# A four-layer decoder on one core: scatters past a stage border, two quantised normalisations by groups, and a down product in units of two chunks

**Trace summary.** The page is one execution under the profiler, slowest core; times in us unless marked ns, Lnnn a source line. Parts: engine busy times, 40 slices in busy tenths (PEclk is TensorE's granted clock), DMA queues, the critical chain, the costliest instruction groups (busy, mean ns, idle before and its releaser), DMA issues. The chain is left out here.

```text
span 2338.1 us, 42849 instructions
## 1 busy us (share of the span) xinstructions
PE 1946.6 (83%) x11785; PEld 1304.0 (56%) x11798; DVE 1386.7 (59%) x3460; ACT 1037.9 (44%) x2747; POOL 734.1 (31%) x727
## 2 busy tenths in 40 slices
PE   4999999997999899938899999689665688988455
PEld 2666666664555566625666667445423457777233
DVE  3665655564777344426444434559788447777587
ACT  2545454553222221102344444367587227666265
POOL 2333333231000004434455556423100136566210
PEclk9999999998999988859999999899867889899687
DMA  9960000000000001142677776300100111111100
GB/s 308 276 180 0 0 0 0 0 1 1 0 0 0 1 6 64 57 140 100 148 173 164 162 168 97 86 1 1 57 0 1 60 26 33 36 30 38 30 17 20
DMA packets 144004, 145.06 MB, mean 62 GB/s; under 512 B 49216, under 2 KB 133408, under 8 KB 143136
## 3 DMA queue, kind: packets, MB, share of 16 engines
q1 hardware_dynamic: 120864, 113.81, 17.2%
q0 software_dynamic: 23040, 30.01, 7.3%
HBM read 137.12 MB, written 66.44 MB: 87 GB/s over the span
## 5 line engine op out<-in xcount | busy, mean ns | idle before, releaser
L1471 POOL DMA_INDIRECT expert_sums<-moe_rows_in,moe_to x128 | 198.0, 1547 | 155.8 <-DMA expert_sums<-moe_rows_in,moe_to 86.1
L1542 PE MATMUL moe_gate<-moe_places,moe_xt 128*128 x512 | 175.8, 466 | 2.8 <-issue 1.9
L1729 DVE COPY moe_ht_e<-moe_turned 128x256 f32<-128x256 f32 x128 | 54.3, 425 | 195.6 <-PE moe_turned L1550 195.6
L529 ACT ACTIVATE ga_prob<-ga_score,ga_neg_max 128x128 f32<-128x128 f32 x256 | 99.5, 390 | 154.1 <-DVE ga_neg_max L438 154.1
L2811 POOL TENSOR_TENSOR wa_low<-wa_low,wa_top 128x512 f32<-128x512 f32 x128 | 133.3, 1041 | 101.3 <-DVE wa_top L3012 99.9
L251 POOL TENSOR_TENSOR ga_q_inv<-ga_q_sum,half 128x4 f32<-128x4 f32 x64 | 64.5, 1008 | 312.2 <-DVE ga_q_sum L421 312.2
L979 POOL DMA_INDIRECT slot_x<-early x96 | 94.2, 981 | 127.1 <-issue 69.1
L3009 DVE SCALAR_TENSOR_TENSOR wa_low<-wa_score,early 128x512 f32<-128x512 f32 x128 | 87.7, 685 | 63.6 <-PE wa_score L2850 61.0
L347 PE MATMUL ga_summed<-ga_wo,ga_out_t 128*128 128x256 f32 x512 | 122.6, 383 | 0.7 <-ACT ga_out_t L537 0.7
L285 PE MATMUL ga_proj<-early,ga_xt 128*128 128x512 f32 x256 | 122.2, 600 | 0.0
L347 PEld LDWEIGHTS ga_summed<-ga_wo,ga_out_t 128*128 128x128 f32 x512 | 98.2, 192 | 40.6 <-issue 29.2
(11 more groups left out here) (452 smaller groups left out, 4912.0 us busy)
## 6 DMA issues: line engine op xcount, KB each, us to landing
moe_places<-in_L_ffn_packed SPq DMA_DIRECT2D x128, 608.0 KB
slot_x<-zeros SPq DMA_DIRECT2D x24, 1076.0 KB, 16.8
moe_rows_in<-slot_x SPq DMA_DIRECT2D x128, 134.5 KB, 2.7
wa_v<-v_ctx SPq DMA_DIRECT2D x16, 180.0 KB, 3.1
x<-in_x SPq DMA_DIRECT2D x1, 2048.0 KB, 8.5
ctxt<-in_ctx_t SPq DMA_DIRECT2D x1, 2048.0 KB, 13.0
early<-in_L_xattn_Wq SPq DMA_DIRECT2D x1, 2048.0 KB, 17.0
ga_wo<-in_L_xattn_Wo SPq DMA_DIRECT2D x1, 2048.0 KB, 18.8
```

The lines of the kernel that those rows point to most:

```text
L529: last = act.activation(prob[:, n % 2, part], score[:, n % 2, part], ACT.Exp, bias=neg_max[:, n % 2, h:h + 1], accum_out=total[:, n % 2, h ...
L1471: pool.indirect_dma_start(out=mem.sums[j % SUMS], out_offset=bass.IndirectOffsetOnAxis(ap=to[:, j:j + 1], axis=0), in_=y[:, j, :], in_offs ...
L1542: last = pe.matmul(both[j % 2][:, 0:2 * FE], xt[:, j % 2, c, :], packed[:, place, c * 2 * FE:(c + 1) * 2 * FE].rearrange("p a n -> p (a n) ...
```

**Timings so far.**

| engine | busy, us | share of the span |
|---|---|---|
| TensorE matmul | 1946.6 | 83% |
| VectorE | 1386.7 | 59% |
| ScalarE | 1037.9 | 44% |
| GpSimd | 734.1 | 31% |

**Task.**

```python
x = x + _L1_xattn_ref(_layernorm(x), ...)            # linear attention
x = x + _L1_ffn_ref(_layernorm(x), ...)              # MoE: 32 experts, top 6, capacity, plus a shared expert
x = x + _L2_xattn_ref(_layernorm(x), cond, ...)      # q from int8-rounded rows and weights, softmax attention
x = x + _L2_ffn_ref(_layernorm(x), ...)              # gated gelu, fp8 operands, hidden 1024
x = x + _L3_xattn_ref(_layernorm(x), ...)            # windowed attention, 32 heads
x = x + _L3_ffn_ref(_layernorm(x), ...)              # ternary weights, int8-rounded rows, silu gate, hidden 1024

def _qdq(x):                                         # layer 2: rows rounded by their own largest value
    s = jnp.maximum(jnp.max(jnp.abs(x), axis=-1, keepdims=True) / 127.0, 1e-08)
    return jnp.clip(jnp.round(x / s), -127.0, 127.0) * s

ff_gate = _qdot(x, w_gating[0])                      # layer 2 FFN, _qdot rounds both operands to float8
activations = jax.nn.gelu(ff_gate) * _qdot(x, w_gating[1])
outputs = _qdot(activations, w_linear)
```

**Change tried.** It has four parts.

- Router: the scatters of the last two tiles of the third group move from the linear attention to the MoE stage, and the root for the fourth group comes after all scatters of the attention.
- Cross attention: a class `RowsNorm` takes the normalisation and rounding by groups. Variance, root and shift of three groups, the norms of two and the rounding of one are now in the last part of the MoE stage.
- Gelu FFN: the down product is made after each unit of two chunks (16 matmuls), with the four tiles' sums open in four PSUM banks, and one copy per two banks at the end of a group.
- Ternary FFN: the stage ahead of it is gone. The variance of the first 12 tiles and the rounding of the first four are in the last batches of the window attention; the other groups are normalised, rounded and transposed inside the loop over tiles, one group ahead.

```diff
+EARLY_ROWS = (GROUPS - 1) * GROUP - 2
...
-                for g in range(G - 1):
-                    for t in range(g * TG, (g + 1) * TG):
-                        if t == g * TG + 1:
-                            router.root(pool, g + 1)
-                        router.scatter(pool, t)
+                for t in range(EARLY_ROWS):
+                    if t % TG == 1 and t // TG < G - 2:
+                        router.root(pool, t // TG + 1)
+                    router.scatter(pool, t)
+                router.root(pool, G - 1)
 
...
-                for t in range(LASTG * GROUP, B):
+                for t in range(EARLY_ROWS, B):
                     router.scatter(pool, t)
...
+                    if t % GROUP == GROUP - 1 and t < B - 1:
+                        norm.root(pool, t // GROUP, t - GROUP + 1, t + 1)
...
+                        if n >= 2:
+                            for t in range((n - 2) * GROUP + 2 * m, (n - 2) * GROUP + 2 * m + 2):
+                                norm.norm(act, t, n - 2)
...
-                    dve.bn_stats(mem.stats[:, t, :], row)
+                    dve.bn_stats(mem.stats[:, t, :], row).then_inc(stat.sem, 1)
+                    if t % GROUP == GROUP - 1:
+                        g = t // GROUP
+                        dve.wait_ge(stat.sem, stat.at(t))
+                        if g < GROUPS - 1:
+                            norm.variance(dve, t - GROUP + 1, t + 1)
+                        if g >= 1:
+                            norm.shifts(dve, g - 1, (g - 1) * GROUP, g * GROUP)
+                        if g == 2:
+                            norm.scales(dve, 0)
+                            norm.lift(dve, 0)
+                norm.round(dve, 0)
 
...
+class RowsNorm:
+    def __init__(self, nc, ctx, name, mem, sb, rows, out, values):
+        self.mem, self.rows, self.out, self.values = mem, rows, out, values
+        self.mean, self.diff, self.var, self.rstd, self.shift, self.top, self.scale = (
+            sb(f"{name}_{x}", [P, B]) for x in ("mean", "diff", "var", "rstd", "shift", "top", "scale"))
...
+    def then(self, dve, ins):
+        ins.then_inc(self.step.sem, 1)
+        self.done += 1
+        dve.wait_ge(self.step.sem, self.done)
+    def variance(self, dve, a, b):
+        stats = self.mem.stats[:, a:b, :]
+        m, d, v = self.mean[:, a:b], self.diff[:, a:b], self.var[:, a:b]
+        dve.tensor_tensor(m, stats[:, :, 1], stats[:, :, 4], ALU.add)
+        dve.tensor_tensor(d, stats[:, :, 1], stats[:, :, 4], ALU.subtract)
+        self.then(dve, dve.tensor_tensor(v, stats[:, :, 2], stats[:, :, 5], ALU.add))
+        dve.tensor_tensor(d, d, d, ALU.mult)
+        self.then(dve, dve.tensor_scalar(v, v, 1.0 / H, LN_EPS, ALU.mult, ALU.add))
+        dve.scalar_tensor_tensor(v, d, 0.25, v, ALU.mult, ALU.add).then_inc(self.var_ready.sem, 1)
+    def root(self, pool, n, a, b):
+        pool.wait_ge(self.var_ready.sem, self.var_ready.at(n))
+        pool.tensor_tensor(self.rstd[:, a:b], self.var[:, a:b], self.mem.half[:, 0:b - a], ALU.pow).then_inc(self.rooted.sem, 1)
+    def shifts(self, dve, n, a, b):
+        dve.wait_ge(self.rooted.sem, self.rooted.at(n))
+        dve.scalar_tensor_tensor(self.shift[:, a:b], self.mean[:, a:b], -0.5, self.rstd[:, a:b], ALU.mult, ALU.mult).then_inc(self.shifted.sem, 1)
+    def norm(self, act, t, n):
+        act.wait_ge(self.shifted.sem, self.shifted.at(n))
+        act.activation(self.rows(t // GROUP)[:, t % GROUP, :], self.mem.x[:, t, :], ACT.Identity,
+                       bias=self.shift[:, t:t + 1], scale=self.rstd[:, t:t + 1]).then_inc(self.normed.sem, 1)
+    def scales(self, dve, g):
+        a, b = g * GROUP, (g + 1) * GROUP
+        step = self.mem.x_step[:, a:b]
+        dve.wait_ge(self.normed.sem, self.normed.at(b - 1))
+        self.then(dve, dve.tensor_reduce(self.top[:, a:b], self.rows(g), AX.X, ALU.max, apply_absolute_value=True))
+        if self.values:
+            self.then(dve, dve.tensor_scalar(step, self.top[:, a:b], 1.0 / 127.0, 1e-8, ALU.mult, ALU.max))
+        else:
+            self.then(dve, dve.tensor_scalar(step, self.top[:, a:b], 1e-5, 1.0 / 127.0, ALU.max, ALU.mult))
+        dve.reciprocal(self.scale[:, a:b], step).then_inc(self.scaled.sem, 1)
+    def lift(self, dve, g):
+        dve.wait_ge(self.scaled.sem, self.scaled.at(g))
+        for k in range(GROUP):
+            t, row = g * GROUP + k, self.rows(g)[:, k, :]
+            dve.tensor_scalar(row, row, self.scale[:, t:t + 1], ROUND, ALU.mult, ALU.add).then_inc(self.lifted.sem, 1)
+    def lift_beside(self, act, t, bias):
+        g, row = t // GROUP, self.rows(t // GROUP)[:, t % GROUP, :]
+        act.wait_ge(self.scaled.sem, self.scaled.at(g))
+        act.activation(row, row, ACT.Identity, bias=bias, scale=self.scale[:, t:t + 1]).then_inc(self.lifted.sem, 1)
+    def round(self, dve, g):
+        for k in range(GROUP):
+            t, row, out = g * GROUP + k, self.rows(g)[:, k, :], self.out(g)[:, k, :]
+            dve.wait_ge(self.lifted.sem, self.lifted.at(t))
+            if self.values:
+                ins = dve.tensor_scalar(out, row, ROUND, self.mem.x_step[:, t:t + 1], ALU.subtract, ALU.mult)
+            else:
+                ins = dve.tensor_scalar(out, row, ROUND, None, ALU.subtract)
+            ins.then_inc(self.rounded.sem, 1)
...
-                norm(0)
-                norm(1)
-                norm(2)
+                for t in range(2 * GROUP, 3 * GROUP):
+                    norm.norm(act, t, 2)
                 move_x(0)
-                norm(3)
+                for t in range(3 * GROUP, B):
+                    norm.norm(act, t, 3)
...
-                variance(0, GROUP)
-                variance(GROUP, B)
-                shifts(0, GROUP, 0)
-                shifts(GROUP, B, 1)
-                for g in range(G):
-                    scales(g)
-                    lift(g)
-                    if g >= 1:
-                        round_x(g - 1)
-                round_x(G - 1)
+                norm.variance(dve, (G - 1) * GROUP, B)
+                norm.scales(dve, 1)
+                norm.lift(dve, 1)
+                norm.shifts(dve, G - 1, (G - 1) * GROUP, B)
+                norm.round(dve, 1)
+                for g in range(2, G):
+                    norm.scales(dve, g)
+                    norm.lift(dve, g)
+                    norm.round(dve, g)
...
-        downs = [bank(f"downs{j}") for j in range(TG // 2)]
+        downs = [bank(f"downs{j}", 2) for j in range(TG // 2)]
...
-                def down(q):
-                    n = q * U + U - 1
+                def down(n):
+                    q, u = divmod(n, U)
                     pe.wait_ge(made.sem, made.at(n, 2))
                     pe.wait_ge(excess.sem, excess.at(n, 1))
-                    for k in range(TG // 2):
-                        if q >= 1:
-                            pe.wait_ge(y_moved.sem, y_moved.at(q - 1, k))
-                        for i in range(2):
-                            cols = slice((k * 2 + i) * P, (k * 2 + i + 1) * P)
-                            for f in range(FC):
-                                pe.matmul(downs[k][:, 0, i * H:(i + 1) * H], small[:, q % 2, f, cols], w.wd[:, f, :], start=(f == 0), stop=False)
-                            for f in range(FC):
-                                last = pe.matmul(downs[k][:, 0, i * H:(i + 1) * H], over[:, q % 2, f, cols], twice[:, f, :], start=False, stop=(f == FC - 1))
-                        last.then_inc(downed.sem, 1)
+                    if u == 0 and q >= 1:
+                        pe.wait_ge(y_moved.sem, y_moved.at(q - 1, TG // 2 - 1))
+                    for t in range(TG):
+                        out = downs[t // 2][:, t % 2, 0:H]
+                        cols = slice(t * P, (t + 1) * P)
+                        for f in range(u * UC, (u + 1) * UC):
+                            pe.matmul(out, small[:, q % 2, f, cols], w.wd[:, f, :], start=(f == 0), stop=False)
+                            last = pe.matmul(out, over[:, q % 2, f, cols], twice[:, f, :], start=False, stop=(f == FC - 1))
+                    last.then_inc(downed.sem, 1)
 
                 pe.wait_ge(doubled.sem, 1)
                 gate_of(0)
@@ -2450,9 +2382,10 @@
                     lin_of(n)
                     if n + 2 < N:
                         gate_of(n + 2)
-                    if n >= U and n % U == 2:
-                        down(n // U - 1)
-                down(G - 1)
+                    if n >= 2:
+                        down(n - 2)
+                down(N - 2)
+                down(N - 1)
 
             @block.scalar
...
                 def finish(q):
+                    act.wait_ge(downed.sem, downed.at(q * U + U - 1))
                     for k in range(TG // 2):
-                        act.wait_ge(downed.sem, downed.at(q, k))
                         if q >= 1:
                             act.wait_ge(added.sem, added.at(q - 1, 2 * k + 1))
```

(124 more changed lines are left out.)

78 lines of the change are left out of this document (25 added, 53 removed).

**Estimate beforehand.** In three of four stretches it took a hand-over between stages, not the work inside one, to end last. Savings of 21 + 8 + 14 + 14 = 57 us off 2347 gave about 2290 us, range 2275 to 2306.

**After the run.** Change in run time: -2.7%.

The changed kernel takes 2282.69 us, median of 4 runs (2274.27 to 2285.6), against 2346.4 us for the kernel before in the same series (4 runs, 2337.39 to 2347.43). The ratio is 0.9731, with a 95% interval of 0.9696 to 0.9766: faster by 63 us, with the interval's ends at (1 - 0.9766) x 2346 = 55 and (1 - 0.9696) x 2346 = 71 us. The forecast was 2290 us with a range of 2275 to 2306.

A forecast was written before the change was run, and what follows sets the result against it.

The forecast's parts named there:

- End of the linear attention: Linear attention to MoE: with the fourth group's root after six scatters instead of 18, VectorE sets the end, about 21 us off.
- That the moved scatters do not come back: MoE stage: the twelve postponed scatters (15 us) fit in the 21.25 us GpSimd later waits for its last slots.
- Start of the cross attention: Normalisation work moves under the end of MoE, lengthening VectorE's tail there by some 5 us; estimate 8 us off.
- Gelu FFN: Down products in units of 16 fit under the two other engines: 9 us inside, 5 us at the end, 14 off.
- The way to the other side: Clock stays at half: gelu unit's products 8 us against VectorE's 6, ternary loop and attention tail stretched; 2352 us; slower 0.01.
- Ahead of the ternary FFN: Between the attention's last statistics and the first product: only a transposition, a copy and a bias load stay, 22 us off.
- the term of 2 us: Window attention's last batches: twelve rows of variance and root and four of norm added there cost 2 us more.
- Inside the ternary loop: Four norms just fill ScalarE's 1.88 us waits; VectorE's reduction and rounding cost some 2 us per group, 6 us back.

**Why the prediction was right, and where a term was off.**

The main cause, outright: four places where an engine stood still at or near a hand-over were filled. With one part undone at a time, the kernel takes 20.8 us more (scatters and root at the linear attention's end), 14.5 us more (down product of the gelu FFN in one piece), 13.2 us more (last normalisation as a stage) and 4.9 us more (fourth normalisation at the start of the cross attention). That is 53.4 us of the 63.7 us between the medians of 2346.4 and 2282.69 us. The runs with a part undone belong to another series than the changed kernel's; counted as what each gains less on the kernel before in its own series (2343.99 us), the parts are worth 23.2, 16.9, 15.6 and 7.3 us, together 63.0. Each of these medians carries some 0.3% (7 us), so the distances inside the traces are the better measure: 23.6, 16.1, 23.6 - 9.5 = 14.1 and 8.7 us, together 62.5 us. The busy time of no engine changed by more than 13 us.

- End of the linear attention: forecast 21 us, measured 23.6. The reason was right: GpSimd ended last, at 1025.33, and VectorE 21.3 us earlier. With the scatters of all twelve tiles ahead of the border and only the root moved behind them, the stretch took 39.2 us, against 47.0 before and 23.4 in the changed kernel, so in this order the root's place is worth 7.8 us and the twelve scatters 15.8 us. Forecast was one sum for both. Of the 2.6 us more, 2.3 are the border: 6.6 us lay between GpSimd's last operation and the next stage before the change, 4.3 us between VectorE's last and the next stage after it. Why the second is shorter is not shown; with only the root moved VectorE ended last too (at 1024.6), and it was 5.0 us. GpSimd gives a scatter every 1.28 us (0.97 us and 0.30 of issue). The Trainium skill, "DMA: Bandwidth & Descriptors", section "SWDGE vs HWDGE vs iDMA", says that for a DMA issued from GpSimd its own cores compute the descriptors; the trace agrees in so far as each scatter shows 0.97 us of GpSimd's time.
- That the moved scatters do not come back: right. GpSimd's wait for the last slots went from 21.25 to 5.48 us, and with scatters and root put back it took 432.4 us against 431.1 from the MoE stage's first operation to the last expert's product.
- Start of the cross attention: forecast 8 us, measured 8.7. The forecast had VectorE's tail before the border grow by some 5 us and the start of the attention lose more: from the last expert's product to the next stage's first operation it took 38.5 us instead of 33.8, and from there to the first transposition 0.0 instead of 13.5. TensorE's idle time ahead of that transposition fell from 17.10 to 8.09 us. With this part undone it took 47.6 us again from the last expert's product to the transposition (38.5 with it).
- Gelu FFN: forecast 9 us inside and 5 us at the end, measured 10.0 and 6.1. The forecast read it from one wait of ScalarE behind 64 down products. (It called the product waited for a gate product; the row is the value product's, the second factor of the gated gelu.) ScalarE's wait there fell from 6.77 to 1.62 us (the longest is now 2.31), and all its waits for value products sum to 4.7 us where they were 14.8. The way to the other side that was named for this part, a clock that stays at half so that a unit's products outlast VectorE, did not come: the granted clock of the stage's first 40 us rose from 0.63 to 0.82, and in those 40 us it made no difference, as VectorE's 59 operations filled them at either. Behind the piece of 64 the clock did count, but less than the size: with the down product alone put back, 16 of the 64 ran at half clock, which cost 1.7 us beside a wait of 7.27 (an estimate from the times of eight matmuls, 1.91 and 1.84 against 1.04 us).
- Ahead of the ternary FFN: forecast 22 us off ahead of the loop and 2 us lost in the attention's last batches (its net of 14 us is 22 - 2 - 6). Measured: from the window attention's last statistics to the first gate product 3.5 us instead of 28.7, 25.2 us off. From VectorE's last scaling of scores in that attention to those statistics it took 18.6 us instead of 17.0, which looks like the loss that was forecast and is not: with this normalisation put back as a stage of its own it still took 18.5 us. So the normalisation cost 0.1 us there, and the term of 2 us came near by luck. What the runs show in its place is TensorE at half clock sooner: in that run, whose window attention has the code of the kernel before, four transpositions 1.9 us behind that last scaling took 1.11 us, and 0.66 before. Why it falls sooner stays open. Net 25.2 - 1.6 = 23.6.
- Inside the ternary loop: this step missed, in its size and above all in its cause. It read: ScalarE's wait of 1.88 us just takes four norms, and VectorE's reduction and rounding cost 2 us per group, 6 us in all. The loop became 9.5 us longer (101.9 to 111.4 us), and 8.5 us of that hung on the place of one copy of ScalarE's, which waits for TensorE. The copy of the next group's transposed rows stood ahead of the third tile's rounding, TensorE makes those transpositions behind the next tile's eight gate and value products, and ScalarE waited 3.31 us in the first group and 4.99 us in the last, where TensorE ran at half clock (its four gate products took 1.91 us instead of 1.03). With the copy issued behind that rounding and nothing else changed the loop took 102.9 us, with VectorE at 95.9 us of work and ScalarE at 77.9 us as before. VectorE's additions do lengthen the loop where the forecast put them, the first distance between scaled products of each group being 7.63 to 7.85 us against 6.45 to 6.46 with the normalisation as a stage, some 4 us in all. But elsewhere that loop wins part of it back: the kernel before has six distances of 7.3 us, the one with the stage put back five of 7.1 to 7.3, and the one with the late copy has one of 7.44. Net, the added work costs 1.0 us against the loop before the change and 2.0 us against the loop with that stage put back (100.9 us). The forecast looked at how much work each engine got and not at whom each new operation waits for. The Trainium skill, "Perfetto Trace Analysis", section "Tensor Engine Instruction (MATMUL, LD_WEIGHTS)", states that ScalarE and VectorE take their instructions strictly first in, first out; the trace agrees, since the scaled product, ready at 2173.34, started at 2175.32, right behind the copy.

That the total came out near the forecast is in part luck, as misses cancel. In the last FFN the way from the attention's statistics to the first gate product gave 3.2 us more than its term and the attention's end took 0.4 us less, while the loop took 3.5 us more: 14.1 us net against 14. The first border gave 2.6 us more, the gelu FFN 2.1 and the cross attention 0.7, so the four parts come to 62.5 us where 57 were forecast. Between the medians it is 63.7 us, 7 us beyond the forecast, which is as much as one kernel's medians carry.

**What to carry to other kernels.**

Where no engine is busy for more than nine tenths of a stretch, look at the borders first: which engine ends last there, and whether what it still does is needed before the border or could stand under a later wait of the same engine. A piece of work that is spread into small units must be small against the slack of the engine that waits behind it; 64 matmuls in one piece stalled two other engines for up to 7.3 us, 16 for at most 2.3. And when work is threaded into a loop, list for every new operation what it waits for and what stands behind it in its queue: one copy, issued one place too early, cost 8.5 us, and all the rest of the added work 1 to 2 us. And undo a part before its loss is believed: a loss of 1.6 us that fitted the forecast was still there with the part undone.

**What the runs showed that was not expected.**

- The same window attention took 249 to 261 us in the traces, in kernels that are alike there but for the normalisation in its last batches. From its first to its last scaling of scores: 259.8 us before, 259.3 after, 256.2 and 254.2 in two of the experiments, 258.6 to 260.9 in three, and 249.1 in the one with the router's part undone. TensorE's granted clock over the stretch was 0.92 before and after and 0.97 where it took 249.1. This is as much as the smaller two parts of the change are worth, and it is why the parts are judged here by distances and not by medians alone. Windows of that run and of the changed kernel:

```profile
1895.00:2144.00 249.00, 221.40 (x3700) 175.03 (x3698) 193.57 (x349) 175.73 (x326) 163.08 (x157) 0.97 0.17 33
```

```profile
1870.00:2129.00 259.00, 232.19 (x3696) 184.07 (x3696) 194.28 (x349) 177.35 (x326) 163.03 (x157) 0.92 0.15 32
```

- Distances at the borders repeat to within 0.3 us from run to run: 23.4, 23.4, 23.4 and 23.2 us for the first border in the changed kernel and three experiments that have the router's part.
